# Six looked-up tiles for four in the last layer of a graph network, with three PSUM banks of edge weights for four

## The chip, the cores and the metric

One core of a Trainium2 chip. The metric is the device time of one execution in microseconds (us); the times shown are medians of several executions of the same program. TensorE (PE in the profile, its weight loads PEld), VectorE (DVE), ScalarE (ACT), GpSimd (POOL) and SyncE (SP) run side by side, each with its own queue of instructions that it takes in order, and wait for one another by semaphores.

## The reference

Four graph layers run one after the other on 3125 nodes of 16 channels and 100000 edges, sorted by destination. Each takes relu(layernorm(x)) and adds its result to x. Only the last layer is touched by the change; it computes

```
h        = relu(edge_attr @ W1 + b1)                # 100000 x 128
weights  = (h @ W2 + b2).reshape(-1, 16, 16)        # a 16 x 16 matrix for each edge
src      = node_attr[edge_index[0]]                 # a row for each edge: the look-up
messages = einsum('ei,eio->eo', src, weights)
out      = segment_sum(messages, edge_index[1]) + node_attr @ root
```

## The kernel before

The edges lie in 800 tiles of 128, sixteen tiles to a chunk, 50 chunks. The last layer (n = 3) runs chunk by chunk, in pairs in a loop; two sets of buffers (s = 0, 1) alternate.

The source rows of a chunk reach `gat` in two ways. GpSimd gathers the rows of `CT - PT[3]` tiles, each with one indirect DMA (`gather_chunks`, L686), in two parts: those whose place in their half of the chunk lies under 4 (`FIRST3`) and the others (`SECOND3`); VectorE gives the parts free one by one (`s_gfree[3]`, `s_gfree_b`). The last `PT[3]` tiles are looked up without GpSimd: SyncE loads the digits of their indices, VectorE turns them into one-hot columns (`columns`, four instructions, L1556), TensorE multiplies these with the node table in SBUF (`pick3`, eight matmuls that add up, L2441), VectorE keeps the right high digit (`keep_high3`, L1902), TensorE folds it (`fold3`, L2449), and ScalarE puts it into `gat` (`put_in3`, L1035).

The sixteen tiles are worked on as eight steps j of two tiles (j and j + 8). For each step TensorE makes the edges' 16 x 16 weights (`weights3`, L2394) into a whole PSUM bank, `p_w[j % 4]`; VectorE multiplies them with the rows (`multiply`, L1918) and sums (`add_up`, L1925). `s_mfree[3]` counts the banks that VectorE has read: the increment for step j stands at the head of `add_up(j)`, which comes behind `multiply(j + 1)`; it waits until `multiply(j)` is done.

Short names in what follows: W0 to W7 are the weights of the eight steps, M0 to M7 their products, H01 and H23 the two halves of `hidden_sums` (L2372) for the next chunk, T `turn_attributes`, R0 and R1 the two `add_roots` (L1935), which add up the rooted rows of the first and second four steps of each half. The orders that are written out by hand:

- TensorE (`chunk3`, L2465): W0 W1, T, W2 W3, H01, pick for the next chunk, W4 to W7, H23, fold for the next chunk.
- VectorE (`chunk3`, L1905): columns for the next chunk, M0, M1, sum 0, M2, sum 1, M3, sum 2, M4, sum 3, keep_high3 for the next chunk, M5, R0, sum 4, M6, sum 5, M7, sums 6 and 7, R1.

So the pick for chunk c + 1 stands in TensorE's queue ahead of W4 of chunk c. Behind every tenth chunk VectorE runs `scan_block` (16 scans, L1640). The banks are `p_acc` and `p_pick` (one tile `p_ends`), `p_xt`, `p_c` and `p_d` (in `p_pair`), `p_a` and `p_b` (in `p_pair`), `p_e`; the pick is written into `p_pick`, W3 and W7 into `p_acc`.

Of the kernel before, what the change touches and what calls it, by code (L numbers as in the profile page):

```python
# [5 lines left out]
ALU = mybir.AluOpType  # L6
# [8 lines left out]
C = 16  # L15
E = 100000
EP = 128
# [3 lines left out]
CT = 16  # L21
CHUNKS = TILES // CT
PAIRS = CHUNKS // 2
NP = 112
# [3 lines left out]
B = LO // NP  # L28
# [4 lines left out]
HALF = CT // 2  # L33
# [8 lines left out]

STEPS = TILES // DC
assert STEPS % DU == 1
PT = {0: 3, 1: 6, 2: 12, 3: 4}
UNITS = {n: [(o, min(4, PT[n] - o)) for o in range(0, PT[n], 4)] for n in PT}
UN = {n: len(UNITS[n]) for n in PT}
RING = {0: 1, 1: 4, 2: 3, 3: 1}
CR = C + 1
# [1 line left out]

FIRST3 = [t for t in range(CT - PT[3]) if t % HALF < HALF // 2]
SECOND3 = [t for t in range(CT - PT[3]) if t % HALF >= HALF // 2]
assert all(t % HALF >= HALF // 2 for t in range(CT - PT[3], CT))
DT = TILES // 8
SG = 2
G_ACT = 2
# [30 lines left out]
def gnn_program(nc, x, src, dst, edge_attr, edge_weight, w1_0t, b1_0, w2_0t, b2_0,  # L88
# [17 lines left out]
    with ExitStack() as ctx:  # L106
# [104 lines left out]
        tabs = tabs_r[:, :, :, 0:H * C]  # L211
# [33 lines left out]
        p_ends = ps("p_ends", (128, 2 * 512))  # L245
# [5 lines left out]
        p_e = ps("p_e")  # L251
        p_hid = [p_a, p_b]
        p_hid0 = [p_a, p_b, p_e, p_a]
        p_ab = [p_c, p_d]
        p_w = [p_c, p_d, p_e, p_acc]


        s_in = sem("s_in")
# [790 lines left out]
        def _(dve):  # L1049
# [453 lines left out]
            def sorted_order():  # L1503
# [382 lines left out]
                c.link(v.memset(tail[:, :], 0.0))  # L1886
                dve.sem_inc(s_gfree[3], 2)
                dve.sem_inc(s_gfree_b, 2)
                dve.sem_inc(s_mfree[3], 4)
                dve.sem_inc(s_picked[3], 2)  # L1890
                dve.sem_inc(s_masked[3], 1)
                dve.sem_inc(s_folded[3], 2)
# [4 lines left out]
                def keep_high3(s, chunk):  # L1897

                    dve.wait_ge(s_picked[3], chunk + 3)

                    dve.wait_ge(s_folded[3], chunk + 1)
                    v.scalar_tensor_tensor(masked3[:, s, :], lob[3][:, s, 1, :], row_high[:, 0:1],  # L1902
                                           p_pick[0:NP, 0:PT[3] * EP], ALU.is_equal, ALU.mult).then_inc(s_masked[3], 1)

                def chunk3(c, i, s, chunk, i_next, more=True):  # L1905

                    weighted = [t.rearrange("p t a c -> p (t a c)").rearrange("p (u o i) -> p u o i", u=2, o=C)
                                for t in (pr[:, :, :, :], ab[:, :, :, :], mt[:, :, :, :])]
                    rows = gat[:, s, :, 0:C].rearrange("p (u j) c -> p j u c", u=2)
                    sums = m[:, :, 0, :].rearrange("p (u j) c -> p j u c", u=2)  # L1910

                    def multiply(j):

                        dve.wait_ge(s_mlp[3], chunk * HALF + j + 1)
                        if j >= 3:

                            c.wait(back=2)
                        c.mark(v.tensor_tensor(weighted[j % 3],  # L1918
                                               p_w[j % 4][0:EP, :].rearrange("p (u o i) -> p u o i", u=2, o=C),
                                               rows[:, j].unsqueeze(2).to_broadcast((EP, 2, C, C)), ALU.mult))  # L1920

                    def add_up(j):

                        dve.sem_inc(s_mfree[3], 1)  # L1924
                        c.mark(v.tensor_reduce(sums[:, j], weighted[j % 3], AX_X, ALU.add))  # L1925

                    at = bass.ds(i * (2 * CT) + s * CT, CT)

                    def add_roots(part):


                        these = slice(part * HALF // 2, (part + 1) * HALF // 2)
                        to, summed, rooted_rows = (t.rearrange("p (u j) c -> p u j c", u=2)[:, :, these, :] for t in
                                                   (wide[:, at, :], m[:, :, 0, :], gat[:, s, :, C:2 * C]))
                        return v.tensor_tensor(to, summed, rooted_rows, ALU.add)  # L1935

                    if more:
                        columns(3, i_next, 1 - s, chunk + 1, range(B))
                    dve.wait_ge(s_gat[3][s], (i + 1) * (len(FIRST3) * 16))
                    multiply(0)  # L1940
                    for j in range(1, HALF):
                        if j == HALF // 2:
                            dve.wait_ge(s_gat_b[s], (i + 1) * (len(SECOND3) * 16))
                            dve.wait_ge(s_put_in[3], chunk + 2)
                        multiply(j)

                        c.wait(back=1 if j == HALF // 2 + 1 else min(j, 2))
                        if j == HALF // 2 + 1:
                            add_roots(0).then_inc(s_gfree[3], 1)
                        add_up(j - 1)  # L1950
                        if more and j == HALF // 2:
                            keep_high3(1 - s, chunk + 1)
                    c.wait()
                    add_up(HALF - 1)
                    c.wait()
                    c.link(add_roots(1))
                    dve.sem_inc(s_gfree_b, 1)
# [39 lines left out]
        def _(pe):  # L1997
# [390 lines left out]
            def weights3(i2, j, banks):  # L2388

                pe.wait_ge(s_hs[3], i2 * 4 + j // 2 + 1)  # L2390
                pe.wait_ge(s_mfree[3], i2 * HALF + j + 1)
                for u in range(2):
                    at = ((j % 2) * 2 + u) * EP
                    last = te.matmul(p_w[j % banks][0:EP, u * OO:(u + 1) * OO], hid[:, j // 2, at:at + EP],  # L2394
                                     w2t_3[:, :, :].rearrange("k o i -> k (o i)"), start=True, stop=True)
                last.then_inc(s_mlp[3], 1)
# [37 lines left out]
            def pick3(s, chunk):  # L2434

                pe.wait_ge(s_oht[3], chunk + 1)

                pe.wait_ge(s_masked[3], chunk + 1)
                pe.wait_ge(s_put_in[3], chunk + 1)
                for k in range(2 * B):  # L2440
                    last = te.matmul(p_pick[0:NP, 0:PT[3] * EP], tabs[:, k % B, k // B, :], oht[3][:, s, k % B, :],  # L2441
                                     start=k == 0, stop=k == 2 * B - 1)
                last.then_inc(s_picked[3], 1)

            def fold3(s, chunk):
# [7 lines left out]
            def sorted_order():  # L2453
# [11 lines left out]
                def chunk3(chunk, i_next, s_next):  # L2465

                    for j in range(2):
                        weights3(chunk, j, 4)

                    pe.wait_ge(s_put_in[3], chunk + 2)  # L2470
                    turn_attributes(i_next, s_next)
                    for j in range(2, 4):
                        weights3(chunk, j, 4)
                    pe.wait_ge(s_xts[3], chunk + 2)
                    pe.wait_ge(s_hs[3], chunk * 4 + 4)
                    hidden_sums(0, 1)
                    pick3(s_next, chunk + 1)
                    for j in range(4, HALF):
                        weights3(chunk, j, 4)
                    pe.wait_ge(s_hs[3], chunk * 4 + 6)  # L2480
                    hidden_sums(2, 3)
                    fold3(s_next, chunk + 1)
# [10 lines left out]
                    chunk3(2 * i + 1, i + 1, 0)  # L2493
                chunk3(CHUNKS - 2, PAIRS - 1, 1)
                for j in range(HALF):
                    weights3(CHUNKS - 1, j, 4)
                carry(2)

            pe.wait_ge(s_w2t, 1)
# [35 lines left out]
```

## Time and profile before

| | us |
|---|---|
| median of three runs | 3281.74 (3281.4 to 3287.59) |
| the profiled execution | 3279.69 |
| its span, first to last instruction | 3277.9 |
| PE busy in the span | 2646.0 (81%) |
| DVE busy | 2666.1 (81%) |
| POOL busy | 2234.6 (68%) |
| ACT busy | 1332.2 (41%) |

The last layer takes the stretch from about 2454 us to 3229 us of the span. The profile's busy times are sums over all four layers, which have different limits; a layer is read from windows and timelines of its own stretch. In a timeline each line gives the start, the busy time from the first to the last instruction of the group, the engine and line, the operation, and in brackets how long the engine sat idle before it and what ended that. Instructions of one engine overlap a little, so the distance of two starts is often shorter than a duration.

### The profile page before, as it was taken

The page shows a single profiled execution, that of the slowest core. Times are in us where ns is not written, and L with a number is a line of the kernel's source. Part 1 is how long each engine was busy: PE and PEld are TensorE (multiplying, and loading weights), DVE is VectorE, ACT ScalarE, POOL GpSimd, SP SyncE. Part 2 cuts the span into 40 slices and gives each one's busy share as a digit, 9 for nine tenths or more (in the row PEclk, how much of TensorE's full clock was granted, in tenths as well). Part 3 has the DMA queues.
Part 4 walks back from the last instruction along what each step waited for, and adds up shares of the span by engine and source line. Part 5 has one row for each costly group of instructions (what it writes and reads, how often), then busy time and mean ns, then how long its engine had stood idle before and what let it go on. Part 6 is the DMA issues. An engine that isn't in the chain of part 4 may idle for free.

```text
span 3277.9 us, 55158 instructions
## 1 busy us (share of the span) xinstructions
PE 2646.0 (81%) x15888; PEld 2126.3 (65%) x15888; DVE 2666.1 (81%) x5685; ACT 1332.2 (41%) x2362; POOL 2234.6 (68%) x2311
## 2 busy tenths in 40 slices
PE   5608999899999814999999997888829897989882
PEld 4606877787778703998898985555516565656661
DVE  8855999898989918999988996888827888888883
ACT  0004665565556502676666664555402121212210
POOL 0176777777777367878787883656537777777774
PEclk8656999999989956999999998999959999999996
DMA  3031111111111113211111111444312122111211
GB/s 121 9 110 19 19 19 19 33 19 35 18 34 19 36 22 112 31 31 28 30 31 27 31 27 47 120 120 122 100 35 40 29 57 53 37 51 39 52 32 25
DMA packets 153388, 150.38 MB, mean 46 GB/s; under 512 B 62415, under 2 KB 135349, under 8 KB 150124
## 3 DMA queue, kind: packets, MB, share of 16 engines
q1 hardware_dynamic: 86380, 126.25, 12.9%
q0 software_dynamic: 66944, 23.48, 7.2%
q14 instruction: 49, 0.40, 0.0%
q8 instruction: 15, 0.25, 0.0%
HBM read 119.56 MB, written 30.02 MB: 46 GB/s over the span
## 4 chain that ended last, share of the span: by engine, by line
POOL 25%; PE 24%; DVE 21%; issue 18%; DMA 7%; ACT 1%; DVEq 1%; POOLq 0%; ACTq 0%; SPq 0%
POOL gat L686 21%; PE p_ends L2027 8%; DMA gat<-table,istage 6%; PE p_pair L2229 5%; PE p_pair L2107 3%; DVE prod L1570 3%; DVE stat_m L1194 2%; POOL last_rows L745 2%; DVE wide L1629 2%; DVE wide L1640 2%; POOL starts L735 2%; PE p_ends L2229 2%; DVE onehot L1103 1%; PE p_ends L2120 1%; DVE stat_m L1556 1%
## 5 line engine op out<-in xcount | busy, mean ns | idle before, releaser
L686 POOL DMA_INDIRECT gat<-table,istage x1750 | 1830.6, 1046 | 553.2 <-issue 459.8
L2027 PE MATMUL p_ends<-onehot,stat_m 128*112 128x448 bf16 x4000 | 948.5, 390 | 21.6 <-DVE onehot L1176 10.2
L2027 PEld LDWEIGHTS p_ends<-onehot,stat_m 128*112 128x112 bf16 (+1 forms) x4000 | 874.0, 305 | 76.2 <-issue 53.4
L1176 DVE TENSOR_SCALAR onehot<-iota_lo,lstage 128x448 bf16<-128x448 f16 x1000 | 332.8, 346 | 63.7 <-PE p_ends L2027 63.7
L880 ACT ACTIVATE hid<-p_pair,b1c 128x512 f32<-128x512 f32 x200 | 126.5, 684 | 501.4 <-PE p_pair L2372 501.4
L686 POOL DMA_INDIRECT gat<-table2f,istage x200 | 206.3, 1032 | 133.6 <-ACT wide L1008 79.5
L816 ACT ACTIVATE ea<-iota_lo,lstage 128x448 f16<-128x448 f16 x200 | 122.1, 658 | 293.2 <-PE p_ends L2027 228.7
L2107 PEld LDWEIGHTS p_pair<-w,hid 128*128 128x128 f32 x1600 | 205.8, 202 | 42.1 <-issue 41.0
L2229 PE MATMUL p_pair<-stat_m,tabs 112*112 112x512 f16 x800 | 196.3, 389 | 25.7 <-ACT stat_m L1002 21.6
L2394 PE MATMUL p_pair<-w2t,hid 128*128 128x256 f32 x800 | 208.2, 406 | 8.7 <-DVEq L1924 8.5
L2107 PE MATMUL p_pair<-w,hid 128*128 128x32 f32 x1600 | 212.3, 284 | 0.0
L1556 DVE TENSOR_SCALAR stat_m<-onehot,row_lo 112x512 f16<-112x512 f16 (+1 forms) x350 | 155.2, 502 | 41.9 <-DVE wide L1935 23.9
L2394 PEld LDWEIGHTS p_pair<-w2t,hid 128*128 128x128 f32 x800 | 154.7, 201 | 42.2 <-DVEq L1924 16.4
L735 POOL DMA_INDIRECT starts<-rows,first_edge x56 | 58.6, 1047 | 175.0 <-DVEq L1527 143.3
L2229 PEld LDWEIGHTS p_pair<-stat_m,tabs 112*112 112x112 f16 x800 | 98.9, 133 | 101.2 <-issue 40.9
L1194 DVE TENSOR_TENSOR stat_m<-part_b,hmask_s 128x1792 bf16<-128x1792 bf16 x150 | 162.9, 1086 | 1.7
L1570 DVE SCALAR_TENSOR_TENSOR prod<-onehot,row_high,p_pair 112x1024 f16<-112x1024 f16 x100 | 127.3, 1273 | 44.9 <-PE p_e L2247 20.8
L745 POOL DMA_INDIRECT last_rows<-running,last_edge x84 | 79.4, 945 | 109.5 <-DMA running<-wide 84.8
L2120 PE MATMUL p_ends<-stat_m,tabs 112*119 112x384 f16 x400 | 84.2, 359 | 83.7 <-DVE stat_m L1556 83.2
L2441 PE MATMUL p_ends<-stat_m,tabs 112*112 112x512 f16 x400 | 105.3, 410 | 56.2 <-DVE stat_m L1556 56.2
L786 ACT ACTIVATE hid<-p_pair,b1c 128x512 f32<-128x512 f32 x150 | 97.3, 682 | 107.3 <-PE p_pair L2095 107.3
L2394 PE MATMUL p_ends<-w2t,hid 128*128 128x256 f32 x400 | 105.9, 387 | 37.1 <-DVEq L1924 37.0
(346 smaller groups left out, 5299.5 us busy)
## 6 DMA issues: line engine op xcount, KB each, us to landing
onehot<-digits_t SPq DMA_DIRECT2D x100, 336.0 KB, 4.0
gat<-table,istage POOLq DMA_INDIRECT x1750, 2.4
running<-wide SPq DMA_DIRECT2D x15, 1280.0 KB, 4.6
stat_m<-starts SPq DMA_DIRECT2D x10, 1600.0 KB, 6.4
onehot<-digits_t SPq DMA_DIRECT2D x50, 224.0 KB, 4.2
stat_m<-digits_t SPq DMA_DIRECT2D x50, 178.5 KB
packed<-digits_t SPq DMA_DIRECT2D x25, 336.0 KB
stat_m<-digits_t SPq DMA_DIRECT2D x25, 336.0 KB, 4.3
```

The costliest lines, as they stand in the source:

```text
L686: pool.indirect_dma_start(row(s, t, d), None, table, bass.IndirectOffsetOnAxis(istage[:, s, d, t:t + 1], 0)).then_inc(landed[s], 16)
L735: pool.indirect_dma_start(starts, bass.IndirectOffsetOnAxis(first_edge[:, g:g + 1], 0), rows0[:, g, :], None).then_inc(s_put, 16)
L745: pool.indirect_dma_start(last_rows[:, g, :], None, running, bass.IndirectOffsetOnAxis(last_edge[:, g:g + 1], 0)).then_inc(s_last, 16)
L880: nc.scalar.activation(hid[:, j, :], p_hid[j % 2][:, 0:4 * EP], ACT.Relu, bias=b1c_3[:, 0:1]).then_inc(s_hs[3], 1)
L1176: row = v.tensor_scalar(onehot_row(4, g, 0, k), iota_lo[0:EP, :], lstage[:, s, 0, t:t + 1], None, ALU.is_equal)
L1194: return v.tensor_tensor(out2.rearrange("p (h c) t -> p h c t", h=H), part.unsqueeze(1).to_broadcast((EP, H, C, CT)), mask.unsqueeze(2).to ...
L1556: last = v.tensor_scalar(oht[n][:, s, b, :], digits_of(n, s)[0:NP, 0, :], row_lo[:, b:b + 1], None, ALU.is_equal)
L1570: v.scalar_tensor_tensor(unit_masked(n, u, s), high, row_high[:, 0:1], unit_picked(n, u, s), ALU.is_equal, ALU.mult).then_inc(s_masked[n], 1)
L2027: last = te.matmul(acc, masks[:, s, q, :, g * og + k], onehot_row(ring, g, d, k), start=False, stop=False, skip_group_check=True)
L2107: last = te.matmul(p_ab[s][0:EP, t * 2 * C:(t + 1) * 2 * C], hid[:, j, q * EP:(q + 1) * EP], w2_0[:, :], start=False, stop=True, skip_grou ...
L2229: last = te.matmul(to, tabs[:, b, q, :], oht[n][:, s, b, o * EP:(o + tiles) * EP], start=begin, stop=end)
L2394: last = te.matmul(p_w[j % banks][0:EP, u * OO:(u + 1) * OO], hid[:, j // 2, at:at + EP], w2t_3[:, :, :].rearrange("k o i -> k (o i)"), st ...
```

## The change

`PT[3]` goes from 4 to 6: GpSimd gathers ten tiles of a chunk in place of twelve, and six are looked up. Their picked rows take 6 x 128 = 768 columns, more than a bank; they are written into the whole of `p_pick` and the upper half of `p_acc` (`p_picked3`), by eight matmuls of 256 columns and eight of 512. `p_acc` is thereby no bank for weights any more: `p_w` has three, `weights3` runs with `banks = 3`, and three releases are given at the start in place of four. Step j goes to bank j % 3, so the step that last used the bank of W0 is step 6 of the chunk before, of W1 step 7, of W2 step 5, and of W3 step 0 of the same chunk; the wait in `weights3` is written accordingly. The looked-up tiles now begin at step 2 of the second half, so VectorE waits for `put_in3` ahead of M2 in place of M4.

```diff
-PT = {0: 3, 1: 6, 2: 12, 3: 4}
-UNITS = {n: [(o, min(4, PT[n] - o)) for o in range(0, PT[n], 4)] for n in PT}
+PT = {0: 3, 1: 6, 2: 12, 3: 6}
+UNITS = {n: [(o, min(4, PT[n] - o)) for o in range(0, PT[n], 4)] for n in PT} | {3: [(0, PT[3])]}
...
-assert all(t % HALF >= HALF // 2 for t in range(CT - PT[3], CT))
+
+LOOKED3 = min(t % HALF for t in range(CT - PT[3], CT))
...
-        p_w = [p_c, p_d, p_e, p_acc]
+        p_w = [p_c, p_d, p_e]
+        p_picked3 = p_ends[0:NP, 1024 - PT[3] * EP:1024]
...
-                dve.sem_inc(s_mfree[3], 4)
+                dve.sem_inc(s_mfree[3], 3)
...
-                                           p_pick[0:NP, 0:PT[3] * EP], ALU.is_equal, ALU.mult).then_inc(s_masked[3], 1)
+                                           p_picked3, ALU.is_equal, ALU.mult).then_inc(s_masked[3], 1)
...
-                                               p_w[j % 4][0:EP, :].rearrange("p (u o i) -> p u o i", u=2, o=C),
+                                               p_w[j % 3][0:EP, :].rearrange("p (u o i) -> p u o i", u=2, o=C),
...
                             dve.wait_ge(s_gat_b[s], (i + 1) * (len(SECOND3) * 16))
+                        if j == LOOKED3:
                             dve.wait_ge(s_put_in[3], chunk + 2)
...
-                pe.wait_ge(s_mfree[3], i2 * HALF + j + 1)
+
+                pe.wait_ge(s_mfree[3], i2 * HALF + (max(j + 1, min(j, 1) + 2) if banks == 3 else j + 1))
...
-                for k in range(2 * B):
-                    last = te.matmul(p_pick[0:NP, 0:PT[3] * EP], tabs[:, k % B, k // B, :], oht[3][:, s, k % B, :],
-                                     start=k == 0, stop=k == 2 * B - 1)
+
+                for at in (slice(0, (PT[3] - 4) * EP), slice((PT[3] - 4) * EP, PT[3] * EP)):
+                    for k in range(2 * B):
+                        last = te.matmul(p_picked3[:, at], tabs[:, k % B, k // B, :], oht[3][:, s, k % B, at],
+                                         start=k == 0, stop=k == 2 * B - 1)
...
-                        weights3(chunk, j, 4)
+                        weights3(chunk, j, 3)
```

The last replacement stands at each of the four calls.

## Rows read from the trace of the kernel before

**Rows 1.** Window: busy (count) of PE, PEld, DVE, ACT, POOL; clock; DMA.

```profile
2680.00:2760.00 80.00, 68.18 (x350) 48.42 (x350) 66.00 (x124) 15.39 (x30) 61.26 (x69) 1.00 0.20 34
```

**Rows 2.** Timeline of GpSimd: the gather behind the index copy, two chunks.

```profile
2706.64 0.97 POOL L686 DMA_INDIRECT gat<-table,istage  x1 [0.16 <-POOL istage L676]
...
2721.74 0.97 POOL L686 DMA_INDIRECT gat<-table,istage  x1 [0.16 <-POOL istage L676]
```

**Rows 3.** Timeline of VectorE, one chunk: columns, M0, M4, keep_high3, R0, columns, M0.

```profile
2705.75 1.22 DVE L1556 TENSOR_SCALAR stat_m<-onehot,row_lo 112x512 f16<-112x512 f16 x4 [0.84 <-DVE wide L1935]
2708.80 0.69 DVE L1918 TENSOR_TENSOR pr<-p_pair,gat 128x512 f32<-128x512 f32 x1 [1.83 <-DMA gat<-table,istage]
...
2713.03 0.69 DVE L1918 TENSOR_TENSOR ab<-p_pair,gat 128x512 f32<-128x512 f32 x1
...
2714.23 0.74 DVE L1902 SCALAR_TENSOR_TENSOR prod<-onehot,row_high,p_ends 112x512 f32<-112x512 f16 x1
...
2715.49 0.28 DVE L1935 TENSOR_TENSOR wide<-m,gat 128x128 f32 x1
...
2720.35 1.39 DVE L1556 TENSOR_SCALAR stat_m<-onehot,row_lo 112x512 f16<-112x512 f16 x4 [0.33 <-DVE wide L1935]
2722.87 0.69 DVE L1918 TENSOR_TENSOR pr<-p_pair,gat 128x512 f32<-128x512 f32 x1 [1.13 <-DMA gat<-table,istage]
```

**Rows 4.** Source view of the products' line: M0 of all 50 chunks.

```profile
L1918 DVE TENSOR_TENSOR pr<-p_pair,gat x50: 671/692/693, 2465.7 to 3209.8; 128x512 f32<-128x512 f32 x50
```

**Rows 5.** Timeline, first chunk: the pick, W4 and W5, then M4.

```profile
2469.46 1.93 PE L2441 MATMUL p_ends<-stat_m,tabs 112*112 112x512 f16 x8
...
2471.23 1.89 PE L2394 MATMUL p_pair<-w2t,hid 128*128 128x256 f32 x8
...
2472.38 0.69 DVE L1918 TENSOR_TENSOR ab<-p_pair,gat 128x512 f32<-128x512 f32 x1 [2.16 <-PE p_pair L2394]
```

**Rows 6.** Timelines, layer 1: columns of 768; matmuls of 256, 512; keep_high of 1024.

```profile
1572.55 1.47 DVE L1556 TENSOR_SCALAR hid<-packed,row_lo 112x768 f16<-112x768 f16 x4 [0.23 <-DVE lstage L1187]
...
1578.52 1.04 PE L2229 MATMUL p_e<-hid,tabs 112*112 112x256 f16 x8
1579.39 1.89 PE L2229 MATMUL p_pair<-hid,tabs 112*112 112x512 f16 x8
...
1583.39 1.27 DVE L1570 SCALAR_TENSOR_TENSOR prod<-packed,row_high,p_pair 112x1024 f16<-112x1024 f16 x1
```

**Rows 7.** Timeline of TensorE: pick, W4 W5, W7, H23, fold, W0 W1, W3, H01.

```profile
2707.02 1.93 PE L2441 MATMUL p_ends<-stat_m,tabs 112*112 112x512 f16 x8 [0.90 <-DVE stat_m L1556]
2709.60 1.99 PE L2394 MATMUL p_pair<-w2t,hid 128*128 128x256 f32 x8 [0.65 <-DVEq L1924]
...
2713.22 1.13 PE L2394 MATMUL p_ends<-w2t,hid 128*128 128x256 f32 x4 [0.70 <-DVEq L1924]
2714.28 1.13 PE L2372 MATMUL p_pair<-xt,w1z 32*128 32x256 f32 x8
2715.34 1.08 PE L2449 MATMUL p_xt<-fold_z,prod 112*128 112x32 f32 x8
2716.26 1.97 PE L2394 MATMUL p_pair<-w2t,hid 128*128 128x256 f32 x8
...
2719.15 1.03 PE L2394 MATMUL p_ends<-w2t,hid 128*128 128x256 f32 x4
2720.11 1.13 PE L2372 MATMUL p_pair<-xt,w1z 32*128 32x256 f32 x8
```

**Rows 8.** Timelines around a scan: R1, the next columns; pick, W4 and W5.

```profile
2613.32 0.29 DVE L1935 TENSOR_TENSOR wide<-m,gat 128x128 f32 x1
...
2622.62 1.32 DVE L1556 TENSOR_SCALAR stat_m<-onehot,row_lo 112x512 f16<-112x512 f16 x4 [1.00 <-DVE tail L1643]
...
2623.99 3.66 PE L2441 MATMUL p_ends<-stat_m,tabs 112*112 112x512 f16 x8 [9.16 <-DVE stat_m L1556]
2627.45 3.16 PE L2394 MATMUL p_pair<-w2t,hid 128*128 128x256 f32 x8
```

More of the change, by code:

```diff
@@ L2472, in chunk3 @@
                     for j in range(2, 4):
-                        weights3(chunk, j, 4)
+                        weights3(chunk, j, 3)
                     pe.wait_ge(s_xts[3], chunk + 2)
@@ L2478, in chunk3 @@
                     for j in range(4, HALF):
-                        weights3(chunk, j, 4)
+                        weights3(chunk, j, 3)
                     pe.wait_ge(s_hs[3], chunk * 4 + 6)
@@ L2495, in sorted_order @@
                 for j in range(HALF):
-                    weights3(CHUNKS - 1, j, 4)
+                    weights3(CHUNKS - 1, j, 3)
                 carry(2)
```

## The prediction, made before the changed kernel ran

> **What bounds the kernel now.** I read the windows first, because the share of busy time over the whole span mixes four layers, and only the last layer changes. In an undisturbed 80 us of that layer TensorE is busy 68, VectorE 66 and GpSimd 61 us at granted clock 1.00 [rows 1]: no engine stands out, and busy time doesn't name the bound. The lines of GpSimd in the timeline do: two first-after-the-copy gathers of neighbouring chunks lie 15.10 us apart [rows 2], and that is twelve gathers at 1.26 us without a hole. VectorE in the same chunk is held 1.83 us before M0 by a gather that has not landed, and 1.13 us before the next M0 [rows 3]. Over the layer the first products of chunks 0 and 49 are 744.1 us apart, 15.19 us a chunk [rows 4]. So GpSimd sets the pace, and the others have little slack: VectorE about 15.1 - 1.8 = 13.3 us of work a chunk. A 7 us scan every tenth chunk is caught up again out of that slack: the waits at M0 vanish for a few chunks, but the gathers go on.
>
> **What the change removes.** Two of twelve gathers: GpSimd's need falls to 10 x 1.26 = 12.6 us a chunk. If nothing else moved, the pace would pass to VectorE or TensorE.
>
> **What it adds in work.** (a) The pick grows from eight matmuls of 512 columns to these and eight of 256. The eight of 512 take 1.77 us from their start to the start of W4 [rows 5]. Eight of 256 columns with the same stationary tables stand in layer 1: 0.87 us from start to start of the next group [rows 6]. New pick: 2.64 us. (b) The fold goes from eight records to twelve: its eight take 0.92 us to the start of W0 [rows 7], so 0.46 more. (c) keep_high3 over 768 in place of 512 elements: 0.74 us at 512 [rows 3], 1.27 at 1024 [rows 6], so half of the difference, +0.27. (d) Four columns of 768 elements: 1.47 us in layer 1 [rows 6], against 1.22 and 1.39 for 512 [rows 3]. (e) The digits' load and ScalarE's put_in grow by half; both have chunks of slack ahead of their reader, and cost nothing; if the load did come late, `columns` would show a DMA as its releaser.
>
> **What it adds in waits.** This is the step that matters. With four banks W3 writes a bank that M7 of the chunk before has left, so TensorE runs W0 to W3, the sums and the pick while VectorE is still in the chunk before. With three, W3 writes the bank of W0 of the same chunk, and must wait for M0 of this chunk. TensorE takes its instructions in order, so behind that wait queue the hidden sums H01, the whole pick, and W4. W4 is what M4 waits for. VectorE, also in order, does M1, M2, M3 and their sums and then stands. So each chunk gets a closed loop through both engines:
> - M0 to W3: 0.80 us; TensorE's W4, which today waits for M0's release, starts that long after M0's start (2708.80 to 2709.60) [rows 3, 7].
> - W3 to H01 0.96, and H01 to the pick 1.06, taken from H23 to the fold, which are the same eight matmuls and what follows [rows 7].
> - Pick to W4: 2.64, above.
> - W4 to M4: 1.15, in the first chunk, where M4 did wait for W4 (2471.23 to 2472.38) [rows 5].
>
> M0 to M4 becomes 6.61 us. Today it is 4.23 [rows 3], so VectorE stands 2.4 us a chunk at M4, a wait that comes back every chunk. From M4 to the columns of the next chunk is 7.32 us; every second chunk has a longer pause before them (0.84 against 0.33), mean +0.26; with (c) 7.85 [rows 3]. Columns to M0: 1.47. **Period 6.61 + 7.85 + 1.47 = 15.93 us, against 15.19 now**: 49 periods, 780.6 against 744.1, +36.5 us.
>
> **The scans come out of hiding.** VectorE is now inside the loop the whole time and has no slack. A scan (four of them inside the layer, behind chunks 9, 19, 29 and 39) moves the columns from 0.84 us behind the last sum to 9.0 (2613.32 + 0.29 to 2622.62): 8.2 us [rows 8]. It also leaves TensorE without work for about 9 us (W3 waits for M0), as today, and after such a pause the eight matmuls of the pick took 3.46 us to W4 instead of 1.77, and the eight of W4 and W5 3.16 instead of 1.89: the granted clock was at its lower level, 1.2 GHz, and 3.0 us were lost [rows 5, 8]. The other three pauses lose 2.2 to 2.9, worked out the same way; I take 2.6. Today VectorE's slack takes both in; in the new loop it is W3, H01 and the pick that run slowly, on the path. Per scan 10.8, four of them 43 us.
>
> **Ends.** Chunk 0's M0 waits for the first pick and fold, at the lower clock: eight half matmuls twice 0.87, plus 0.27 and 0.46, +2.5 us. In the last chunk nothing is picked and M4 no longer waits for a gather: -0.8.
>
> Sum: 36.5 + 43 + 2.5 - 0.8 = **+81 us**. The profiled execution took 3279.7 us, 1.8 outside its span of 3277.9, and lies 2 us under the median of the three runs; the same +81 on the median 3281.7 gives **3363 us**, 2.5% slower.
>
> Bounds of what the trace before doesn't show: M0's release to W3 (0.80 in both places where it can be seen; W3 could be later, if TensorE has not finished W2 by then: the walk below leaves it 0.8 us), the 256-column half between 0.86 (half of 512's) and 1.04 (its record's length) and the columns between 1.2 and 1.9 give a period of 15.6 to 16.4. A gain from these alone is excluded, as their sum only grows. With scans between 8 and 12 us each the time is 3335 to 3392.
>
> **A second loop.** That TensorE doesn't come later than this has to be shown. W7 writes W4's bank and waits for M4, whose release VectorE gives only behind the sum of the first half's roots, 2.46 + 0.27 + about 0.2 = 2.9 us behind M4 [rows 3]. From there W7 to H23 1.06, to the fold 1.06, to W0 1.38, to W3 2.89 [rows 7]: W3 is ready 9.3 us behind M4, M0 begins at 7.85 + 1.47 = 9.3 and releases W3 at 10.1. So the first loop is the longer one, by 0.8 us. Closed over TensorE alone (W3 to W4 4.66, to M4 1.15, 9.3 back) the second has a period of 15.1: even if I price VectorE's part too high, the chunk can't become shorter than today's.
>
> **Rivals.**
> 1. *Faster: the reuse of a bank at distance three is hidden.* If W3 were not held by M0, what is left is work: VectorE 4.23 + 7.85 + 1.47 = 13.6 us, TensorE 2.89 + 0.96 + 1.06 + 2.64 + 2.7 (W4 to W6, 0.9 each [rows 5]) + 1.06 + 1.06 + 1.38 = 13.8, GpSimd 12.6. At 13.8: 49 x 13.8 + 4 x 8.2 = 709, -35, +2.5: 3249 us. It decides at a release of W3 about 2.1 us earlier than M0 gives it. For it speaks that GpSimd is the pace today and loses a sixth of its work; against it the wait itself: W3 of chunk c asks for 8c + 4 releases, three are given at the start, so it needs 8c + 1, and the last of these is M0 of the same chunk. Chance 0.08. The Trainium skill (Perfetto Trace Analysis, Identifying the Most-Contended Engine) says to find the engine with the highest occupancy and relieve that first; here occupancy ranks GpSimd last of the three although it sets the pace [rows 1, 2]. The same page (Optimization Strategy) says that a gap which repeats over a stretch can mean too few PSUM buffers, which is the wait at M4 that I forecast.
> 2. *Slower by half: only TensorE's loop holds.* If VectorE's part is shorter than the rows say, the period is 15.1, the scans stay: 49 x 15.1 + 43 = 783, +39, +1.7: 3323 us. Chance 0.05.
> 3. *Slower still: the new pauses lower TensorE's clock in every chunk.* 49 more losses of 2.6 us: +127, about 3490 us. Against it: today's chunk holds waits of 0.90 us on columns and 0.65 and 0.70 on releases [rows 7], and the clock was 1.00 [rows 1]; the new ones have about 1.5 and 0.8. Chance 0.03.
> 4. *The change doesn't do what it says.* The gather lists are computed from the number of tiles, so ten gathers a chunk are certain; nothing here for it.
>
> **How the numbers follow.** The forecast has 0.84. The range takes its own 3335 to 3392 and reaches down to rival 2: 3318 to 3392, a little over 8 in 10. Under 0.2% (6.6 us), about what a measurement of this kernel can tell from no change, would need two errors that cancel: 0.02. Faster 0.08, slower 0.90.
>
> **What would show it.** In the changed kernel M4 (`ab<-p_pair`, the line of the products) waits for TensorE's weights in nearly every chunk, some 2.4 us, 110 to 130 us in all; TensorE's W3 (now into `p_pair`) waits for VectorE's release about 0.8 us; waits of VectorE for gathers all but vanish; GpSimd stands 3 us a chunk; first products lie 15.9 us apart, and 26 to 27 where a scan lies between. I am wrong if M4 doesn't wait, if M0 to M4 is near 4.2 us, or if the period is under 15.

## The result, and the profile after

Four runs of the changed kernel give a median of 3438.38 us (3433.68 to 3444.84), against 3283.06 for the kernel before beside it: a ratio of 1.0472, 95% interval 1.0449 to 1.0495. The profiled execution took 3433.68 us with a span of 3431.8, 154 us more than before; the forecast was +81. From the page's head, of the changed kernel (busy us, share of the span, instructions):

```profile
span 3431.8 us, 56210 instructions
...
PE 2786.3 (81%) x16488; PEld 2223.9 (65%) x16488; DVE 2685.8 (78%) x5685; ACT 1340.1 (39%) x2362; POOL 2154.4 (63%) x2211
```

TensorE is busy 140 us longer than before, though the larger pick and fold make only 50 x (0.87 + 0.46) = 66 us of that. This is the first sign that matmuls got slower and not only later. The waits of the last layer, changed kernel (engine and operation, what it waited for: us in all, times, longest):

```profile
POOL gat L688 <- DVE wide L1937: 274.3, 48, 16.2
DVE ab L1920 <- PE p_pair L2398: 200.7, 49, 7.2
...
PE p_pair L2398 <- DVEq L1926: 111.8, 49, 10.2
```

GpSimd, which set the pace before [rows 2], now stands 274 us. M4 (`ab`) waits for its weights in each of the chunks 0 to 48, and W3 (`p_pair`, x4) for a release in each of 1 to 48; the 49 of either line also counts one wait of another step in the first or the last chunk. The wait of VectorE for gathers is no longer in the list. VectorE in one chunk of the changed kernel, the answer to [rows 3]: M0, M4, R0, columns, next M0.

```profile
2714.07 0.67 DVE L1920 TENSOR_TENSOR pr<-p_pair,gat 128x512 f32<-128x512 f32 x1
...
2720.77 0.69 DVE L1920 TENSOR_TENSOR ab<-p_pair,gat 128x512 f32<-128x512 f32 x1 [2.46 <-PE p_pair L2398]
...
2723.50 0.28 DVE L1937 TENSOR_TENSOR wide<-m,gat 128x128 f32 x1
...
2728.86 1.41 DVE L1558 TENSOR_SCALAR stat_m<-onehot,row_lo 112x768 f16<-112x768 f16 x4 [0.84 <-DVE wide L1937]
2730.19 0.68 DVE L1920 TENSOR_TENSOR pr<-p_pair,gat 128x512 f32<-128x512 f32 x1
```

M0 to M4 is 6.70 us (forecast 6.61), and the next M0 comes 16.12 us behind the first; every second chunk, with the shorter stop ahead of the columns (0.33 us against the 0.84 here), takes 15.6. So this chunk is the forecast one. TensorE in the same chunk: W3, H01, pick, W4, then W6 and W7 as one group, H23, fold, W0 and W1, W2, and the next W3.

```profile
2714.85 1.13 PE L2398 MATMUL p_pair<-w2t,hid 128*128 128x256 f32 x4 [1.39 <-DVEq L1926]
2715.91 1.13 PE L2375 MATMUL p_pair<-xt,w1z 32*128 32x256 f32 x8
2716.97 2.81 PE L2447 MATMUL p_ends<-stat_m,tabs 112*112 112x256 f16 x16
2719.62 1.03 PE L2398 MATMUL p_pair<-w2t,hid 128*128 128x256 f32 x4
...
2721.35 2.10 PE L2398 MATMUL p_pair<-w2t,hid 128*128 128x256 f32 x8
2723.38 1.13 PE L2375 MATMUL p_pair<-xt,w1z 32*128 32x256 f32 x8
2724.44 1.52 PE L2455 MATMUL p_xt<-fold_z,prod 112*128 112x32 f32 x12
2725.80 2.20 PE L2398 MATMUL p_pair<-w2t,hid 128*128 128x256 f32 x8
...
2728.05 1.03 PE L2398 MATMUL p_e<-w2t,hid 128*128 128x256 f32 x4
2730.98 1.13 PE L2398 MATMUL p_pair<-w2t,hid 128*128 128x256 f32 x4 [1.90 <-DVEq L1926]
```

The pause ahead of W3 is 1.39 us here and 1.90 in the next chunk, where 0.8 was forecast. The chunk just before this one shows what that can do. W3, H01, pick, W4 of it:

```profile
2695.96 1.41 PE L2398 MATMUL p_pair<-w2t,hid 128*128 128x256 f32 x4 [1.91 <-DVEq L1926]
2697.30 2.08 PE L2375 MATMUL p_pair<-xt,w1z 32*128 32x256 f32 x8
2699.31 4.85 PE L2447 MATMUL p_ends<-stat_m,tabs 112*112 112x256 f16 x16
2704.00 1.03 PE L2398 MATMUL p_pair<-w2t,hid 128*128 128x256 f32 x4
```

H01 and the pick take nearly twice as long, and from W4 on the matmuls run as before. The granted clock says why; it is the third number from the end of each line (columns as in [rows 1]). The windows are the first chunk shown, the one before it, and the greater part of the layer:

```profile
2714.07:2730.19 16.12, 14.23 (x78) 10.46 (x78) 12.53 (x24) 3.24 (x6) 10.16 (x12) 1.00 0.11 22
2695.00:2714.00 19.00, 17.50 (x78) 12.32 (x78) 12.65 (x24) 3.24 (x6) 9.64 (x11) 0.82 0.23 49
```

```profile
2480.00:3170.00 690.00, 602.58 (x2948) 434.84 (x2948) 497.10 (x922) 121.96 (x226) 374.85 (x419) 0.89 0.19 41
```

In the same 690 us the kernel before has 0.95. With the clock at its lower level, 1.2 of 2.4 GHz, for the pick and what stands around it, M0 to M4 becomes 10.0 us (8.3 where the low stretch is shorter).

**Where the 154 us went.** From the first M0 of chunk 0 to that of chunk 49 it takes 891.0 us against 744.1 [rows 4]: +146.9. I added up the chunks' two parts over the timeline of the products' line. M0 to M4 went from 235.7 to 411.6 us. Of that, 49 x 6.70 = 328.3 is the loop at full clock. The other 83.3 are chunks over it: 28 of 49 lie more than 1.2 us above 6.7, namely the first one, the four behind the scans, which are the longest (11.5, 11.1, 11.0, 10.3), and 23 of the 44 others. M4 to the next M0 went from 508.4 to 479.5. The first M0 comes 7.8 us later, of which 5.2 were there when the layer's first pick began; the last M7 lies 0.85 us closer to the last M0.

A scan now lies on the path. VectorE, changed kernel, behind chunk 9: R1, the scans, the next columns, M0, and M4.

```profile
2647.87 0.29 DVE L1937 TENSOR_TENSOR wide<-m,gat 128x128 f32 x1
2648.61 7.20 DVE L1642 TENSOR_TENSOR_SCAN wide<-same,tail,wide  x16 [0.45 <-DVE wide L1937]
...
2657.15 1.52 DVE L1558 TENSOR_SCALAR stat_m<-onehot,row_lo 112x768 f16<-112x768 f16 x4 [1.00 <-DVE tail L1645]
2658.59 0.68 DVE L1920 TENSOR_TENSOR pr<-p_pair,gat 128x512 f32<-128x512 f32 x1
...
2670.11 0.69 DVE L1920 TENSOR_TENSOR ab<-p_pair,gat 128x512 f32<-128x512 f32 x1 [7.25 <-PE p_pair L2398]
```

M4 to M0 is 17.7 us here (2640.91 to 2658.59) and 9.4 without a scan: +8.3, forecast 8.2.

### The profile page after: what moved, and what is told of

It reads as the page before. It is cut to its first block, busy times and chain, and to the rows that moved or that the text cites. A ratio compares the mean times of both kernels' runs of the same rounds, so it can differ in the third digit from the quotient of the medians.

```text
span 3431.8 us, 56210 instructions
## 1 busy us (share of the span) xinstructions
PE 2786.3 (81%) x16488; PEld 2223.9 (65%) x16488; DVE 2685.8 (78%) x5685; ACT 1340.1 (39%) x2362; POOL 2154.4 (63%) x2211
## 4 chain that ended last, share of the span: by engine, by line
PE 27%; DVE 27%; issue 19%; POOL 18%; DMA 5%; DVEq 2%; ACT 2%; POOLq 0%; ACTq 0%; SPq 0%
POOL gat L688 13%; PE p_ends L2447 6%; PE p_ends L2030 5%; PE p_pair L2232 4%; DMA gat<-table,istage 4%; PE p_pair L2398 3%; DVE m L1927 3%; DVE stat_m L1558 2%; DVE prod L1572 2%; PE p_pair L2375 2%; POOL last_rows L747 2%; DVE stat_m L1196 2%; DVE wide L1631 2%; DVE wide L1642 2%; PE p_pair L2110 2%
## 5 line engine op out<-in xcount | busy, mean ns | idle before, releaser
L688 POOL DMA_INDIRECT gat<-table,istage x1650 | 1749.2, 1060 | 778.2 <-issue 431.5
L2398 PE MATMUL p_pair<-w2t,hid 128*128 128x256 f32 x1200 | 333.7, 406 | 112.2 <-DVEq L1926 111.8
L882 ACT ACTIVATE hid<-p_pair,b1c 128x512 f32<-128x512 f32 x200 | 126.5, 683 | 630.4 <-PE p_pair L2375 630.4
L2398 PEld LDWEIGHTS p_pair<-w2t,hid 128*128 128x128 f32 x1200 | 218.8, 195 | 194.1 <-DVEq L1926 161.9
L1920 DVE TENSOR_TENSOR ab<-p_pair,gat 128x512 f32<-128x512 f32 x150 | 102.4, 682 | 203.2 <-PE p_pair L2398 200.7
L1558 DVE TENSOR_SCALAR stat_m<-onehot,row_lo 112x768 f16<-112x768 f16 (+1 forms) x350 | 161.5, 521 | 42.2 <-DVE wide L1937 23.9
L2447 PE MATMUL p_ends<-stat_m,tabs 112*112 112x512 f16 (+1 forms) x800 | 194.4, 416 | 0.0
L2447 PEld LDWEIGHTS p_ends<-stat_m,tabs 112*112 112x112 f16 x800 | 127.5, 172 | 65.2 <-issue 50.0
```

Of the source, the lines that this page charges most:

```text
L688: pool.indirect_dma_start(row(s, t, d), None, table, bass.IndirectOffsetOnAxis(istage[:, s, d, t:t + 1], 0)).then_inc(landed[s], 16)
L882: nc.scalar.activation(hid[:, j, :], p_hid[j % 2][:, 0:4 * EP], ACT.Relu, bias=b1c_3[:, 0:1]).then_inc(s_hs[3], 1)
L1558: last = v.tensor_scalar(oht[n][:, s, b, :], digits_of(n, s)[0:NP, 0, :], row_lo[:, b:b + 1], None, ALU.is_equal)
L2447: last = te.matmul(p_picked3[:, at], tabs[:, k % B, k // B, :], oht[3][:, s, k % B, at], start=k == 0, stop=k == 2 * B - 1)
```

## The experiments

The theory after the result: the loop M0, W3, H01, pick, W4, M4 costs what was forecast, and the pause of TensorE ahead of W3 is longer than forecast and lowers its clock in over half of the chunks. The rival: the slow picks have another cause (the matmuls of 256 columns, the shared bank, the greater TensorE load).

**Fill the pause.** Three matmuls of 0.43 us each, whose sums nobody reads, between W2 and W3 of the changed kernel; then one alone (`range(1)`).

```diff
-                    for j in range(2, 4):
-                        weights3(chunk, j, 3)
+                    weights3(chunk, 2, 3)
+                    for _ in range(3):
+                        te.matmul(p_ends[0:EP, 0:OO], hid[:, 0, 0:EP],
+                                  w2t_3[:, :, :].rearrange("k o i -> k (o i)"), start=True, stop=True)
+                    weights3(chunk, 3, 3)
```

> The changed kernel with three more matmuls of 256 columns (0.43 us each, 1.3 us in all) on TensorE between W2 and the wait of W3; their sums are read by nobody. Theory 'loop and clock': the changed kernel's chunk is the loop M0, W3, sums, pick, W4, M4 (6.7 us from M0 to M4 at the upper clock), and in some 28 of 49 chunks the clock falls after TensorE's pause of 1.4 to 1.9 us at W3, which makes it 8.3 or 10.0. With the pause filled the clock stays up: M0 to M4 is 6.7 nearly everywhere, and the time falls by 50 to 80 us, to 3360 to 3390, although 64 us of work are added. Theory 'work': TensorE's added work is what costs; 64 us more of it change nothing at best and give up to 3500.

> Run 1 with one matmul of 0.43 us in TensorE's pause at W3 in place of three; it leaves pauses of about 1.0 us in one chunk and 1.5 in the next. Theory 'loop and clock': what the clock costs goes by the length of the pause, so chunks at 10.0 us become rarer than in the changed kernel (22 at over 9 us among 50, four of them behind a scan) but need not vanish: 3365 to 3410. Rival, that anything more on TensorE costs its own time: over 3440.

Measured: three, 3367.93 us (3362.09 to 3374.08), ratio 1.0270 (1.0247 to 1.0294); one, 3368.2 us in a single run. Giving TensorE 64 us more to do took 70 us off the time. With three, TensorE's added matmuls, W3 with what is left of its pause, the pick, and W4:

```profile
2704.74 1.46 PE L2480 MATMUL p_ends<-w2t,hid 128*128 128x256 f32 x6
2706.81 1.13 PE L2398 MATMUL p_pair<-w2t,hid 128*128 128x256 f32 x4 [0.61 <-DVEq L1926]
...
2708.93 2.81 PE L2447 MATMUL p_ends<-stat_m,tabs 112*112 112x256 f16 x16
2711.57 1.03 PE L2398 MATMUL p_pair<-w2t,hid 128*128 128x256 f32 x4
```

The pick is at 2.81 us, and M0 to M4 is 6.70 in all chunks but the first and the four behind scans; over the 690 us the clock is 0.96. The excess over 49 x 6.70 falls from 83.3 to 18.5 us. The rival is out: the same pick of the same shape in the same bank runs at full speed.

**Fill elsewhere.** The same three matmuls at two other places of the changed kernel. First on the loop, between the pick and W4:

```diff
                     pick3(s_next, chunk + 1)
+                    for _ in range(3):
+                        te.matmul(p_ends[0:EP, 0:OO], hid[:, 2, 0:EP],
+                                  w2t_3[:, :, :].rearrange("k o i -> k (o i)"), start=True, stop=True)
```

Then behind W7, where they move TensorE's arrival at W3 but put nothing next to the pause:

```diff
                     for j in range(4, HALF):
                         weights3(chunk, j, 3)
+                    pe.wait_ge(s_masked[3], chunk + 3)
+                    for _ in range(3):
+                        te.matmul(p_ends[0:EP, 0:OO], hid[:, 2, 0:EP],
+                                  w2t_3[:, :, :].rearrange("k o i -> k (o i)"), start=True, stop=True)
```

The wait that goes in with them is for VectorE's reading of the picked rows; no idle time of TensorE stands ahead of the added matmuls in the trace.

> The changed kernel with three more matmuls of 0.43 us a chunk on TensorE, the same three as in the run that put them into the pause ahead of W3, but now behind the pick and ahead of W4, where TensorE does not stand; nobody reads their sums. The pause at W3 stays. The theory says that it is this pause at which the clock falls: the low clock stays in over half of the chunks, each chunk's path is some 1.3 us longer (more where the clock is low), and the time is 3490 to 3530 us. The rival says that it does not matter where TensorE gets more work, and that any filling of it holds the clock: then the gain of 64 us that the filled pause gave comes here too and only the 1.3 us a chunk on the path, 64 us, stand against what is left: about 3432 us or less.

> The changed kernel with the three matmuls of 0.43 us a third time in another place: behind W7 and ahead of H23, 5 us before TensorE comes to W3; nobody reads their sums. Nothing is put into the pause itself, but TensorE comes to W3 1.3 us later, and so the pauses of 1.9 and 1.4 us shrink to 0.6 and 0.1. If the length of the pause is what lowers the clock, this does the same as the matmuls between W2 and W3: M0 to M4 at 6.7 us in all but the first chunk and those behind scans, 3360 to 3380 us. If it matters that there are matmuls right ahead of W3, or only how much work TensorE has in a chunk, it does no more than the three matmuls behind the pick, which took 24 of 83 us away (there with 64 us of their own on the path, here with none): 3405 us or more.

Measured: on the loop, 3472.64 us (3469.75 to 3477.18), ratio 1.0579 (1.0561 to 1.0596); behind W7, 3370.06 us (3368.64 to 3371.25), ratio 1.0264 (1.0247 to 1.0281). TensorE with them on the loop: W3 behind its unchanged pause, pick, the three.

```profile
2695.28 1.36 PE L2398 MATMUL p_pair<-w2t,hid 128*128 128x256 f32 x4 [1.91 <-DVEq L1926]
...
2698.58 4.90 PE L2447 MATMUL p_ends<-stat_m,tabs 112*112 112x256 f16 x16
2703.31 1.46 PE L2485 MATMUL p_ends<-w2t,hid 128*128 128x256 f32 x6
```

And behind W7: the three, then (lines left out) the next W3 with its pause, the pick, and the next W3.

```profile
2702.73 1.46 PE L2488 MATMUL p_ends<-w2t,hid 128*128 128x256 f32 x6
...
2710.43 1.13 PE L2398 MATMUL p_pair<-w2t,hid 128*128 128x256 f32 x4 [0.83 <-DVEq L1926]
...
2712.55 2.81 PE L2447 MATMUL p_ends<-stat_m,tabs 112*112 112x256 f16 x16
...
2726.05 1.13 PE L2398 MATMUL p_pair<-w2t,hid 128*128 128x256 f32 x4 [0.32 <-DVEq L1926]
```

Behind W7 the gain is that of the filled pause, with no matmul next to it: that TensorE stands for less time is enough, whatever runs right ahead of W3. On the loop both expectations missed. The base of M0 to M4 rose by the 1.3 us (to 8.00), the pauses stayed, and the low clock stayed in 18 chunks, but not in 28: the excess over 49 x 8.00 is 58 us, not 83. So more work elsewhere also holds the clock up in some chunks, by 25 us, against 65 for the shorter pause. This leaves one thing untested: these runs don't tell the length of a pause from the share of its time that TensorE stands. Filling the pause lowers both; the matmuls on the loop leave the length and lower the share a little, as the chunk gets longer.

**One part alone.** Four tiles as before, and only the three banks; then the same with one matmul in the pause.

```diff
-        p_w = [p_c, p_d, p_e, p_acc]
+        p_w = [p_c, p_d, p_e]
...
-                dve.sem_inc(s_mfree[3], 4)
+                dve.sem_inc(s_mfree[3], 3)
...
-                                               p_w[j % 4]...
+                                               p_w[j % 3]...
...
-                pe.wait_ge(s_mfree[3], i2 * HALF + j + 1)
+                pe.wait_ge(s_mfree[3], i2 * HALF + (max(j + 1, min(j, 1) + 2) if banks == 3 else j + 1))
...
-                        weights3(chunk, j, 4)
+                        weights3(chunk, j, 3)
```

The last replacement stands at each of the four calls.

> The kernel before with four looked-up tiles and twelve gathers, but three banks of weights and the changed waits. Theory 'loop and clock': W3 waits for M0, so M0 to M4 is 0.8 + 0.96 + 1.06 + 1.77 + 1.15 = 5.7 us at the upper clock, 14.6 a chunk, still under GpSimd's 15.1; but TensorE now stands at W3 for 2 to 3 us while VectorE waits for gathers, so the clock falls in many chunks, M0 to M4 becomes 7 to 8.5, and the time comes out at 3310 to 3370. Theory 'work': fewer banks alone cost nothing, 3283 within 7.

> The run with four tiles and three banks, with one more matmul of 0.43 us a chunk in the pause of TensorE ahead of W3; nobody reads its sum. The theory that this pause lowers the clock says that M0 to M4 then takes 5.8 us in all but the chunks behind the scans, and that the time is 25 to 30 us less than the 3323.5 us without it: 3290 to 3300 us. The rival, that the low clock of that run has another cause, says no gain: 3323 us or more.

Measured: 3323.54 us (3314.46 to 3325.04), ratio 1.0123 (1.0101 to 1.0145); with the one matmul 3308.56 (3304.92 to 3311.24), ratio 1.0079 (1.0063 to 1.0096). So the third bank alone makes the kernel slower, with TensorE's and GpSimd's work unchanged: M0 to M4 is 5.83 us (forecast 5.7), the scans are exposed (M4 to M0 17.3 us there and 8.9 without one, and of VectorE's waits for gathers, which made up for them before, 1 us is left), and 14 chunks are slow. The filling gave 15 us where I had put 25 to 30. It worked in every chunk I had named but two, the first (7.1 us) and one more; I had counted in the losses behind the scans, which stay (19.0 us of excess are left of 35.2). That one more chunk is telling. TensorE with one matmul, W3 of chunk 3, its pick, then W3, H01 and pick of chunk 4:

```profile
2517.92 1.13 PE L2394 MATMUL p_pair<-w2t,hid 128*128 128x256 f32 x4 [1.36 <-DVEq L1924]
...
2520.04 1.94 PE L2441 MATMUL p_ends<-stat_m,tabs 112*112 112x512 f16 x8
...
2533.33 1.43 PE L2394 MATMUL p_pair<-w2t,hid 128*128 128x256 f32 x4 [1.89 <-DVEq L1924]
2534.69 2.08 PE L2372 MATMUL p_pair<-xt,w1z 32*128 32x256 f32 x8
2536.70 3.66 PE L2441 MATMUL p_ends<-stat_m,tabs 112*112 112x512 f16 x8
```

Of that run's chunks without a scan ahead of them it is the only one whose pause is 1.89 us (the others have 0.7 to 1.4), and the only one in which the clock fell, the first aside. All runs with the queue behind W3 side by side, pauses read from the timeline of TensorE, slow chunks (over 1.2 us above the run's own base) without chunk 0 and the four behind scans (the second line is from the last experiment below):

| run | usual pauses ahead of W3, us | slow of 44 chunks |
|---|---|---|
| changed kernel | 1.90 and 1.39 in turn | 23 |
| changed kernel, one scan of 16 | 1.90 and 1.39 in turn | 24 |
| three matmuls on the loop | 1.90 and 1.39 | 13 |
| three banks alone | 1.64 and 1.26 | 10 |
| one matmul in the pause | 1.47 and 0.96 | 2 |
| three banks, one matmul | 1.2 to 1.4 and 0.7 to 1.0, once 1.89 | 1 |
| three matmuls behind W7 | 0.83 and 0.32 | 0 |
| three matmuls in the pause | 0.61, or none | 0 |

**Take the queue away.** Six tiles and three banks, but the pick ahead of W3 and H01 behind W4, so that nothing of M4's path stands behind the wait for M0; in the second kernel VectorE also makes the columns one chunk earlier, at the end of the chunk, so that the pick need not wait for them.

```diff
-                    for j in range(2, 4):
+                    weights3(chunk, 2, 3)
+                    pick3(s_next, chunk + 1)
+                    for j in range(3, 5):
                         weights3(chunk, j, 3)
...
                     hidden_sums(0, 1)
-                    pick3(s_next, chunk + 1)
-                    for j in range(4, HALF):
+                    for j in range(5, HALF):
```

VectorE in the second, where the first pair stands at the head of the chunk and the second ahead of R1:

```diff
-                    if more:
-                        columns(3, i_next, 1 - s, chunk + 1, range(B))
...
+                    if further:
+                        columns(3, i + 1, s, chunk + 2, range(B))
```

> The changed kernel, only TensorE's order changed: the pick stands ahead of W3, and the sums H01 behind W4, so that W4 is no longer queued behind pick and sums when W3's bank comes free. Theory 'loop and clock': M3 and M4 wait under 1 us, M0 to M4 is 5.0 us at the upper clock, 14.3 a chunk, about 3275; TensorE now stands ahead of the pick for 2 to 3 us until the columns are there, and if the clock falls there the pick takes twice as long, M0 to M4 is about 7.5 and the time up to 3350. Theory 'work' (same work, same banks): no change from 3438.

> Run 4 (pick ahead of W3) with one more edit: VectorE makes the columns one chunk earlier, between the sum 7 and R1 of the chunk before, so that TensorE finds them there when it comes to the pick. Theory 'loop and clock': M3 no longer waits, TensorE has no pause ahead of the pick, the period goes from 14.3 to TensorE's own 13.8, and after a scan the pick is already done; 49 x 13.8 and four times 9 give 712 in place of 743, so 3255, range 3235 to 3275: better than the kernel before. Rival: the pick was not what M3 waits for, no change from 3286.

Measured: 3286.55 us (3278.97 to 3293.12), ratio 1.0012 (1.0000 to 1.0025); with early columns 3248.41 us (3243.89 to 3255.81), ratio 0.9889 (0.9869 to 0.9909), faster than both kernels. The order alone gives 152 us back with the same banks and the same work. In the first, the pick waits for the columns, and M3 for W3:

```profile
2715.04 2.81 PE L2447 MATMUL p_ends<-stat_m,tabs 112*112 112x256 f16 x16 [0.75 <-DVE stat_m L1558]
```

```profile
2718.84 0.69 DVE L1920 TENSOR_TENSOR pr<-p_pair,gat 128x512 f32<-128x512 f32 x1 [0.88 <-PE p_pair L2398]
```

M0 to M4 is 5.13 us, the period 14.0 or 14.5, shorter than the 15.1 of before, but the exposed scans eat that up. In the second, TensorE runs from W2 through the pick to W3 without a hole:

```profile
2715.74 1.03 PE L2399 MATMUL p_e<-w2t,hid 128*128 128x256 f32 x4
2716.61 2.77 PE L2448 MATMUL p_ends<-stat_m,tabs 112*112 112x256 f16 x16
2719.21 1.89 PE L2399 MATMUL p_pair<-w2t,hid 128*128 128x256 f32 x8
```

M0 to M4 is 4.33 or 4.83 in turn, the period 13.1 or 14.1, the clock 0.98, and behind scans M0 to M4 is 4.4 to 4.7. M3's wait isn't gone as expected: in every second chunk, this one too, it still waits 0.56 us for W3. Chunks 0 to 49 take 703.9 us against 744.1.

**Keep four banks.** Six tiles, the pick and the keep in two parts (four tiles, then two, which are written over the first half of the same bank once VectorE has kept the four), so that `p_acc` stays a bank for weights. TensorE makes the second pick between H23 and the fold, VectorE keeps it behind sum 4.

```diff
+                    pick_rest3(s_next, chunk + 1)
...
+                        if more and j == HALF // 2 + 1:
+                            keep_rest3(1 - s, chunk + 1)
```

> Six looked-up tiles and ten gathers as in the changed kernel, but four banks of weights as before: the pick is made in two parts into the one bank, four tiles ahead of W4 and two behind the sums H23, and keep_high3 likewise. All the added work of the change is there and 0.2 us more, but W3 no longer waits for M0 of its chunk. Theory 'loop and clock': M0 to M4 is back at 4.2 to 4.5, VectorE's period some 13.7, TensorE's 14.0; 49 x 14.0 and four scans of 8.2 give 3255, range 3230 to 3285. Theory 'work': the looked-up tiles themselves are too dear, 3330 to 3440.

Measured: 3319.03 us (3315.19 to 3322.99), ratio 1.0121 (1.0103 to 1.0139), 34 us above the range of the theory and below that of its rival, so both missed. M0 to M4 is back at 4.17 in most chunks (5.1 to 5.6 in the others, as in the kernel before), so with four banks the wait at M4 is gone there, as expected. But the second pick comes late for VectorE in every chunk, and the fold waits for VectorE in turn: first the waits of that run in the last layer, then the two places of one chunk on VectorE and TensorE.

```profile
DVE prod L1912 <- PE p_ends L2464: 48.9, 49, 1.6
```

```profile
2716.73 0.48 DVE L1912 SCALAR_TENSOR_TENSOR prod<-onehot,row_high,p_ends 112x256 f32<-112x256 f16 x1 [1.03 <-PE p_ends L2464]
```

```profile
2717.27 1.77 PE L2472 MATMUL p_xt<-fold_z,prod 112*128 112x32 f32 x12 [0.57 <-DVE prod L1912]
2718.85 3.42 PE L2409 MATMUL p_pair<-w2t,hid 128*128 128x256 f32 x8
```

49 us go to the new wait, and here the clock falls behind a pause of 0.57 us (W0 and W1 take 3.42 us; one chunk earlier, behind a pause of 0.57 us as well, 1.97). So the length of a pause is not all that decides, and no limit can be read from the table above.

**The scans by themselves.** One of the 16 scans in each of the four blocks inside the layer, in the kernel before and in the changed one; the other 15 channels of these blocks are left out.

```diff
-def scan_block(link, o):
+def scan_block(link, o, channels=range(C)):
-    for f in range(C):
+    for f in channels:
...
-scan_block(cb.link, o)
+scan_block(cb.link, o, range(1))
```

> The kernel before, with 1 of the 16 scans in each of the four scan blocks inside the last layer (the other 15 channels of those four blocks are left out; the block behind the last chunk is whole). That takes 6.7 us of VectorE away four times. Theory 'the scans are hidden today': the time falls by no more than 10 us, to 3273 or above. Rival, that they are on the path before the change too: it falls by 25 to 38 us, to 3246 to 3260.

> The changed kernel with the same 1 of 16 scans in the four inner blocks (the other 15 channels left out). Theory 'the scans come out of hiding': each block now costs its length and the low clock behind it, so the time falls by 27 us at least, and up to 43 where the shorter pause leaves the clock higher: 3395 to 3411. Rival: they are as hidden as before, 3430 to 3440.

Measured: before 3281.74 us (ratio 0.9993, 0.9981 to 1.0005): the scans cost nothing there. After 3399.14 us (3390.55 to 3412.43), ratio 1.0337 (1.0312 to 1.0363), 39 us less than with all scans. That they come out of hiding is shown from both sides. The low clock stayed in 29 chunks. The profiled execution, the slowest of the four (3412.43), shows chunks 0 to 49 in 867.8 us, 23 less: M4 to the next M0 takes 26 less, as four times 6.7 would, and M0 to M4 3 more. Where the rest of the 39 comes from isn't shown.

## Why the prediction was wrong in size

**Right, with their sizes.** GpSimd set the pace, and its two gathers less brought nothing in this order. The loop from M0 over W3, H01, the pick and W4 to M4 holds in every chunk where the clock is up: 6.70 us against 6.61; periods of 16.1 and 15.6 in turn against a mean of 15.93. The scans come on the path, 8.3 against 8.2 each. That a gap which repeats can mean too few PSUM buffers, as cited with the forecast from the Trainium skill (Perfetto Trace Analysis, Optimization Strategy), the trace agrees with: the waits at M4 make nearly all of the 200.7 us in their line, and with four banks they are gone in most chunks; the order of the pick, with three banks, took them away too. The end gave 0.85 against 0.8; the 5.2 us at the start weren't forecast. From the first pick to M0 it took 2.6 us more (forecast 2.5), but that the two agree is luck: the pick itself cost 0.9 more where 1.74 was put, and W0, which ran at the low clock, 0.95 more where nothing was.

**Wrong: "A second loop", the pause of 0.8 us.** I had W7 wait for M4's release, "given only behind the sum of the first half's roots", 2.9 us behind M4. The trace shows W6 and W7 as one group that starts at 2721.35 and lasts 2.10 us (1.89 where nothing waits, [rows 5]), and H23 at 2723.38, before R0 even starts at 2723.50. In the same chunk, VectorE's sum 3 and TensorE's weight load for W7:

```profile
2721.38 0.68 DVE L1927 TENSOR_REDUCE m<-pr 128x32 f32<-128x512 f32 x1
...
2722.31 0.73 PEld L2398 LDWEIGHTS p_pair<-w2t,hid 128*128 128x128 f32 x4 [0.34 <-DVEq L1926]
```

So W7 was released at about 2722.3, 1.5 us behind M4's start and not 2.9. In VectorE's program keep_high3, M5 and R0 stand ahead of that release; but the last thing that the program waits for there is sum 3, which ended at 2722.06, and R0 ran only after the release had been given. TensorE is back at W3 at 2730.98 - 1.90 = 2729.08, that is 8.3 us behind M4 and not 9.3, and the pauses are 9.4 + 0.8 - 8.3 = 1.9 and 8.9 + 0.8 - 8.3 = 1.4 us.

**Wrong because of it: rival 3, "the new pauses lower TensorE's clock in every chunk", put at 0.03.** I dismissed it by today's waits of 0.9 and less [rows 7] and by "about 1.5 and 0.8" for the new ones; the 1.5 is above each of these three, and nothing in the forecast shows where it is from. [Rows 7] are one chunk. Over the layer, the kernel before holds longer waits for releases, from its list of waits:

```profile
PE p_ends L2394 <- DVEq L1924: 37.0, 28, 1.8
```

In 20 of its chunks TensorE stands for 1.2 to 1.8 us ahead of W7, and behind four of these pauses the clock fell (at 2548, 2852, 3019 and 3186 us). So the trace before already showed that such a pause can lower the clock, and that most didn't. At 1.9 and 1.4 us a chunk the argument doesn't hold: the clock fell in 16 of the 20 chunks with the longer pause (1.5 in one of them, 1.9 in the rest) and in 7 of the 24 with 1.4. The term of the sum for the clock was 4 x 2.6 = 10.4 us; it measured 83.3. The run with the three matmuls behind W7 is the check on this: its pauses are 0.83 and 0.32, and it took 3370.06 us, 7 us from the forecast of 3363. The Trainium skill (TensorE: Matmul & The Clock Gate, "HAM oscillation — how this bites in real kernels") tells of a kernel that stops between its groups of matmuls and pays the throttled clock anew at each one. The trace agrees with it in kind, with slow picks in 23 of 44 chunks without a scan, and not in length: the section puts that kernel's stops at about 3 to 5 us, here 1.9 and 1.4 were enough, and the measurement decides.

The books: chunks 0 to 49 were forecast at +36.5 + 43 = 79.5 us and took 146.9. The difference of 67.4 is, but for 0.1, 72.9 more for the clock and 4.4 more for M0 to M4 (49 x 0.09), and 10.0 less between M4 and the next M0. With 5.3 at the start that makes +154 from +81.

**Open.** Why the clock stayed up in chunks 14, 16 and 38, whose pauses were 1.90 as well, and in 17 of the 24 with 1.39, isn't shown, nor whether it is the pause's length or TensorE's share of idle time that decides. Nor is why one matmul of 0.43 us, which leaves 1.47, is nearly as good as three. That the third bank was the wrong price for two gathers is shown only for this order: with the pick ahead of W3 it pays.

## What to carry to other kernels

When a bank's reuse distance shrinks, list everything that stands behind the newly waiting instruction in its engine's queue, and move what the other engine needs ahead of the wait: here this, with the columns made earlier, turned +4.7% into -1.1%. Work out the length of every new pause of TensorE from both sides, and price the lower clock for the matmuls behind it, not only the pause. A profile in which a matmul group of one shape shows two durations, some way below a wait, is to be read for the granted clock first; a few matmuls that nobody needs, put ahead of it, tell whether the pause is the cause.

## What the runs showed of the hardware that was not expected

- A release written behind queued work of VectorE was given before that work ran: sum 3, for which the program waits there, ended at 2722.06, the weight load of W7, which needs the release, began at 2722.31, and R0, ahead of the release in the program, at 2723.50.
- TensorE's clock fell after pauses of under 2 us (1.91 in the chunk shown), and came back within the same chunk: H01 and the pick took 2.08 and 4.85 us, W4 behind them 1.03 as ever.
- More work made the kernel faster: 49 x 1.3 us of unread matmuls in place of idle time took 68 to 70 us off, with the clock at 0.96 in place of 0.89.
